# Query and key parts through DRAM by one write and six reads each, a sixth stage, and the mask of four score units on VectorE

### What is the reference?

```python
x = x + tanh(g_xattn) * attention(layernorm(x), ctx_1024, ctx_1024, wq, bq, wk, bk, wv, bv, wo, bo)
x = x + tanh(g_ffn) * moe(layernorm(x), gate_w, expert_w, expert_b, combine_w)

# attention
q = split(query @ wq.T + bq) * HEAD_DIM ** -0.5
k = split(key @ wk.T + bk);  v = split(value @ wv.T + bv)
scores = where(valid, q @ k.T, -inf)              # valid: causal, as a sequence is one block of 128
out = (softmax(scores) @ v) @ wo.T + bo

# moe
probs = softmax(tokens @ gate_w.T)
top2_w, top2_idx = top_k(probs, 2)
expert_out = silu(tokens @ expert_w[e].T + expert_b[e])          # of all e
out = (sum over the two of expert_out * top2_w) @ combine_w.T
```

### Which lines change?

- The parts in DRAM lie as in SBUF (row, part, half, tokens), and each of queries and keys is kept by one write after all three parts are there, where it was six writes, two after each part.
- The stack is read by six reads of 16 rows each for queries and six for keys, in runs of 1 KB, where it was three and three, the first two of the queries' with broadcast, in runs of whole rows.
- The order of heads in QS and KS changes with that, and with it the heads of a unit and the layout of `neg_max`.
- For units 4 to 7 (the second sequence) TensorE no longer adds the mask; VectorE adds it in four `tensor_tensor_reduce` per unit, which also take the maximum.
- The pipeline has six stages, and the order of all engines' steps and the PSUM banks are new. ScalarE changes between its two tables six times in a step rather than twice.

Of the new orders only those of TensorE (without the calls of `turn`) and VectorE are shown.

```diff
-        neg_max = sb("neg_max", [P, 2, KC, 4, 2])
+        neg_max = sb("neg_max", [P, 2, 4, 2, KC])
         max_part = sb("max_part", [P, 2, 2, H], BF16)
         max_row = sb("max_row", [2 * H, 2, P], BF16)
         eT = w_nat[:, 6:6 + NE].rearrange("p u k (g t) -> p u (k g) t", t=P)
+        unused = sb("unused", [P, 2, 4, P])
         inv_sum = sb("inv_sum", [P, KC, P])
         oT = sb("oT", [P, KC, 2, P])
         oT_hi = sb("oT_hi", [P, KC, 2, P], F32R)
@@ -160,24 +161,24 @@
         table = sb("table", [P, 12])
 
         banks = [ctx.enter_context(nc.psum_tensor(f"bank{i}", [P, 512], F32)) for i in range(8)]
-        STAGES = 5
+        STAGES = 6
         X_T = 3
-        QUERIES = 4
-        C_T = 4
+        QUERIES = 3
+        C_T = 3
         KEYS = 4
         VALUES = 3
         O_PROJ = 3
-        X2_T = 3
+        X2_T = 4
         LOGITS = 4
         MIX_T = 4
         COMB = 4
-        S_BANK = [0, 2, 0, 1, 0, 2, 1, 0]
-        T_BANK = [0, 1, 2, 0, 2, 1, 0, 2]
-        E_BANK = [5, 6, 6, 5, 6, 5, 6, 5]
+        S_BANK = [1, 0, 2, 1, 0, 1, 2, 1]
+        T_BANK = [2, 0, 2, 1, 1, 2, 0, 1]
+        E_BANK = [6, 5, 6, 5, 6, 5, 5, 6]
         O_BANK = [7, 7]
-        ROW_BANK = [4, 3]
-        PREP_BANK = [0, 1, 2, 5, 6, 7]
-        MASK_PE = range(8)
+        ROW_BANK = [4, 4]
+        PREP_BANK = [0, 1, 2, 3, 4, 5, 6, 7]
+        MASK_PE = (0, 1, 2, 3)
 
...
-        q_kept_dram = nc.dram_tensor("q_parts", [3, HD, KC, H // KC, 2 * P], BF16)
-        k_kept_dram = nc.dram_tensor("k_parts", [3, HD, KC, H // KC, 2 * P], BF16)
+        q_kept_dram = nc.dram_tensor("q_parts", [P, 3, KC, 2 * P], BF16)
+        k_kept_dram = nc.dram_tensor("k_parts", [P, 3, KC, 2 * P], BF16)
...
 
-            def keep_parts(part, dram, split, kept, stacked, p):
-
-                wait_alone(sp, stacked, 48 * p)
-                for t, value in enumerate((1, 3, 4)):
-                    wait_alone(sp, split, 4 * p + value)
-                    for a in range(KC):
-                        sp.dma_start(dram[t, :, a, :, :].rearrange("d h t -> h d t"), part[:, t, a, :]).then_inc(kept, 16)
-
-            def rows_of(dram):
-                return dram[:].rearrange("n d a h t -> n d (a h t)")
-
             def keep_queries(p):
-                keep_parts(q_part, q_kept_dram, q_split, q_kept, q_stacked, p)
+                wait_alone(sp, q_stacked, 96 * p)
+                wait_alone(sp, q_split, 4 * p + 4)
+                sp.dma_start(q_kept_dram[:], q_part[:]).then_inc(q_kept, 16)
 
             def keep_keys(p):
-                keep_parts(k_part, k_kept_dram, k_split, k_kept, k_stacked, p)
+                wait_alone(sp, k_stacked, 96 * p)
+                wait_alone(sp, k_split, 4 * p + 4)
+                sp.dma_start(k_kept_dram[:], k_part[:]).then_inc(k_kept, 16)
+
+            def stack(dst, dram, order, done):
+
+                for t, n in enumerate(order):
+                    sp.dma_start(dst[t * HD:(t + 1) * HD].rearrange("p (h a) s t -> p h (a s t)", a=KC),
+                                 dram[:].rearrange("(h d) n a t -> n d h (a t)", d=HD)[n]).then_inc(done, 16)
 
             def stack_queries(p):
-
-                wait_alone(sp, q_kept, 96 * p + 96)
+                wait_alone(sp, q_kept, 16 * p + 16)
                 wait_alone(sp, st_done, 8 * p)
-                src = rows_of(q_kept_dram)
-                dst = QS[:].rearrange("p h s t -> p (h s t)")
-                width = H * 2 * P
-                sp.dma_start(dst[0:3 * HD], src[0].unsqueeze(0).broadcast_to([3, HD, width])).then_inc(q_stacked, 16)
-                sp.dma_start(dst[3 * HD:5 * HD], src[1].unsqueeze(0).broadcast_to([2, HD, width])).then_inc(q_stacked, 16)
-                sp.dma_start(dst[5 * HD:6 * HD], src[2]).then_inc(q_stacked, 16)
+                stack(QS, q_kept_dram, (0, 0, 0, 1, 1, 2), q_stacked)
 
             def stack_keys(p):
-
-                wait_alone(sp, k_kept, 96 * p + 96)
+                wait_alone(sp, k_kept, 16 * p + 16)
                 wait_alone(sp, st_done, 8 * p)
-                src = rows_of(k_kept_dram)
-                dst = KS[:].rearrange("p h s t -> p (h s t)")
-                sp.dma_start(dst[0:3 * HD], src.rearrange("n d x -> (n d) x")).then_inc(k_stacked, 16)
-                sp.dma_start(dst[3 * HD:5 * HD], src[0:2].rearrange("n d x -> (n d) x")).then_inc(k_stacked, 16)
-                sp.dma_start(dst[5 * HD:6 * HD], src[0]).then_inc(k_stacked, 16)
+                stack(KS, k_kept_dram, (0, 1, 2, 0, 1, 0), k_stacked)
...
                 if on[0]:
                     load_context(p[0])
                     load_x(p[0])
-                if on[1]:
+                if on[2]:
+                    load_residual(p[2])
+                if on[1]:
+                    keep_queries(p[1])
                     stack_keys(p[1])
-                    keep_queries(p[1])
                     stack_queries(p[1])
-                    stack_maxima(p[1], 0)
                 if on[0]:
                     keep_keys(p[0])
-                    load_residual(p[0])
-                if on[4]:
-                    store(p[4])
-                if on[1]:
+                if on[5]:
+                    store(p[5])
+                if on[1]:
+                    stack_maxima(p[1], 0)
                     stack_maxima(p[1], 1)
...
-                    h = 8 * a + 2 * g + m
+                    h = 4 * g + 2 * m + a
...
+                if on[3]:
+                    scores_T(p[3], 3)
+                    transpose_maxima(p[3], 1)
+                if on[5]:
+                    expert_unit(p[5], 5)
+                if on[3]:
+                    times_v(p[3], 0)
+                if on[2]:
+                    values(p[2])
+                if on[3]:
+                    times_v(p[3], 1)
+                    scores_T(p[3], 4)
+                    scores_T(p[3], 5)
+                if on[5]:
+                    expert_unit(p[5], 6)
+                if on[3]:
+                    scores_T(p[3], 6)
+                    scores_T(p[3], 7)
+                if on[5]:
+                    expert_unit(p[5], 7)
+                if on[4]:
+                    transpose_xn2(p[4])
+                if on[3]:
+                    times_v(p[3], 2)
+                    times_v(p[3], 3)
+                if on[4]:
+                    router_logits(p[4])
+                if on[1]:
+                    transpose_context(p[1])
+                if on[4]:
+                    transpose_logits(p[4])
+                    expert_unit(p[4], 0)
+                    expert_unit(p[4], 1)
+                if on[1]:
+                    keys(p[1])
+                if on[2]:
+                    scores(p[2], 0)
+                    scores(p[2], 1)
+                    scores(p[2], 2)
+                if on[5]:
+                    transpose_mixture(p[5])
+                if on[1]:
+                    transpose_xn(p[1])
+                if on[2]:
+                    scores(p[2], 3)
+                if on[4]:
+                    expert_unit(p[4], 2)
+                if on[2]:
+                    scores(p[2], 4)
+                if on[4]:
+                    expert_unit(p[4], 3)
+                if on[2]:
+                    scores(p[2], 5)
+                    transpose_maxima(p[2], 0)
+                    scores(p[2], 6)
+                if on[1]:
+                    queries(p[1])
+                if on[5]:
+                    combination(p[5])
+                if on[2]:
+                    scores(p[2], 7)
+                if on[3]:
+                    output_projection(p[3])
+                if on[2]:
+                    scores_T(p[2], 0)
+                    scores_T(p[2], 1)
+                if on[4]:
+                    expert_unit(p[4], 4)
+                if on[2]:
+                    scores_T(p[2], 2)
...
-                    last = v.tensor_reduce(neg_max[:, s, a, :, m], bank[:, :].rearrange("p (g t) -> p g t", g=4), AX_X,
+                    last = v.tensor_reduce(neg_max[:, s, :, m, a], bank[:, :].rearrange("p (g t) -> p g t", g=4), AX_X,
                                            ALU.max, negate=True)
                 else:
                     wait_alone(dve, max_ready, 8 * p + u - 1)
                     for g in range(4):
                         last = v.tensor_tensor_reduce(unused[:, u % 2, g, :], bank[:, g * P:(g + 1) * P], causal,
                                                       -1.0, 3.4e38, ALU.add, ALU.min,
-                                                      accum_out=neg_max[:, s, a, g, m:m + 1])
+                                                      accum_out=neg_max[:, s, g, m, a:a + 1])
                 last.then_inc(max_ready, 1)
...
+                if on[4]:
+                    add_residual(p[4])
+                    statistics_2(p[4])
+                if on[5]:
+                    accumulate(p[5], 1)
+                if on[3]:
+                    normalise(p[3], 0)
+                if on[5]:
```

(261 more changed lines are left out.)

268 lines of the change are left out of this document (46 added, 222 removed).

### Where does the old version spend its time?

How to read it: one execution, slowest core, us unless ns; L and a number is a source line. 1 busy time by engine, 2 the same in 40 slices (tenths; PEclk the granted TensorE clock), 3 DMA queues, 4 the chain that set the end, 5 groups by cost and what they waited for, 6 DMA issues and landing times.

```text
span 1757.1 us, 33770 instructions
## 1 busy us (share of the span) xinstructions
PE 1126.4 (64%) x10742; PEld 909.0 (52%) x10742; DVE 974.9 (55%) x1903; ACT 608.1 (35%) x1200; POOL 592.0 (34%) x901
## 2 busy tenths in 40 slices
PE   4455655775656766556765657856557756557757
PEld 4344444654445654445654445644446644446645
DVE  5334546655556655456654566654566655466545
ACT  3223333432234433234432334332334333234334
POOL 2332233432324432324432334432334432334311
PEclk8787888888888988889877889888888888889889
DMA  5221133221232221222211222211222211222200
GB/s 155 73 73 46 46 79 78 68 64 44 59 78 77 67 58 45 65 78 76 64 51 45 77 78 74 65 51 46 76 78 72 66 50 47 77 78 71 54 27 18
DMA packets 106508, 113.83 MB, mean 65 GB/s; under 512 B 14696, under 2 KB 100336, under 8 KB 100336
## 3 DMA queue, kind: packets, MB, share of 16 engines
q1 hardware_dynamic: 106480, 113.47, 24.4%
HBM read 79.35 MB, written 33.55 MB: 64 GB/s over the span
## 4 chain that ended last, share of the span: by engine, by line
DMA 35%; PE 25%; SPq 22%; issue 10%; DVE 6%; ACT 1%; POOL 0%; DVEq 0%; ACTq 0%; POOLq 0%
DMA QS<-q_parts 26%; SPq L364 11%; PE bank L511 11%; DMA q_parts<-q_part 5%; PE bank L453 4%; DMA QS<-max_row 3%; SPq L401 3%; DVE mix L1076 3%; PE bank L464 2%; PE bank L499 2%; PE bank L483 2%; PE bank L467 2%; PE bank L435 2%; DVE neg_max L1025 1%; SPq L382 1%
## 5 line engine op out<-in xcount | busy, mean ns | idle before, releaser
L1025 DVE TENSOR_REDUCE neg_max<-bank 128x4 f32<-128x512 f32 x256 | 168.4, 685 | 506.9 <-PE bank L467 506.2
L464 PE MATMUL bank<-causal_b,ident_b 128*128 128x512 bf16 x256 | 106.8, 417 | 531.9 <-DMA QS<-q_parts 496.8
L808 ACT ACTIVATE act_e<-bank 128x512 f32<-128x512 f32 x256 | 147.9, 591 | 720.3 <-PE bank L511 624.9
L464 PEld LDWEIGHTS bank<-causal_b,ident_b 128*128 128x128 bf16 x256 | 25.0, 98 | 567.6 <-DMA QS<-q_parts 465.3
L1076 DVE SCALAR_TENSOR_TENSOR mix<-act_e,w_tok,mix 128x256 f32<-128x256 f32 x448 | 293.7, 717 | 3.3 <-ACT act_e L808 3.0
L1231 POOL TENSOR_TENSOR xb<-x_res,bo_row 128x512 f32<-128x512 f32 x32 | 40.9, 1279 | 699.0 <-DVE x L1100 699.0
L511 PE MATMUL bank<-ew_hi,x2T_hi 128*128 128x512 f32 x512 | 237.1, 463 | 2.6 <-DVE x2T_lo L952 2.6
L511 PE MATMUL bank<-ew_lo,x2T_hi 128*128 128x512 f32 x512 | 215.7, 421 | 0.0
L511 PE MATMUL bank<-ew_hi,x2T_lo 128*128 128x512 f32 x512 | 215.0, 420 | 0.0
L1279 POOL TENSOR_SCALAR_AFFINE_SELECT w_nat<-w_nat 128x512 f32<-128x512 f32 x256 | 178.1, 723 | 25.8 <-ACT w_nat L791 24.3
L791 ACT ACTIVATE w_nat<-bank 128x512 f32<-128x512 f32 x256 | 144.3, 592 | 26.4 <-PE bank L483 25.4
(11 more groups left out here) (134 smaller groups left out, 2273.1 us busy)
## 6 DMA issues: line engine op xcount, KB each, us to landing
k_parts<-k_part SPq DMA_DIRECT2D x192, 64.0 KB
KS<-k_parts SPq DMA_DIRECT2D x32, 384.0 KB, 4.6
q_parts<-q_part SPq DMA_DIRECT2D x192, 64.0 KB
QS<-q_parts SPq DMA_DIRECT2D x32, 384.0 KB
x_in<-in_x_dram SPq DMA_DIRECT2D x32, 256.0 KB, 2.9
c_in<-in_ctx_dram SPq DMA_DIRECT2D x32, 256.0 KB, 2.8
x_res<-in_x_dram SPq DMA_DIRECT2D x32, 256.0 KB, 2.8
KS<-k_parts SPq DMA_DIRECT2D x32, 256.0 KB, 5.3
```

The lines of the kernel that those rows point to most:

```text
L464: mm(bank[:, :], ident_b[:], causal_b[:].unsqueeze(1).broadcast_to([P, 4, P]), start=True, stop=False)
L808: nc.scalar.activation(act_e[:, e % 4, :, :], banks[E_BANK[e]][:, :].rearrange("p (f c) -> p f c", f=2), ACT.Silu).then_inc(silu_ready, 1)
L1025: last = v.tensor_reduce(neg_max[:, s, a, :, m], bank[:, :].rearrange("p (g t) -> p g t", g=4), AX_X, ALU.max, negate=True)
```

### What were the times without the change?

| | before |
|---|---|
| time, median of 3 runs | 1761.41 us |
| profiled execution, its time | 1759.01 us |
| its span | 1757.1 us |
| TensorE products busy | 1126.4 us (64%) |
| VectorE busy | 974.9 us (55%) |
| ScalarE busy | 608.1 us (35%) |
| GpSimd busy | 592.0 us (34%) |
| mean granted TensorE clock | 0.833 |
| DMA queue of the loop, share of 16 engines | 24.4% |

### What was predicted before the run?

The prediction took TensorE and VectorE, each at about 32 us a step in fixed order with waits between, to bound a 38 us step. 74 us plus 32 steps gives 1290, with unseen waits 1315 us; range 1230 to 1430.

### Faster or slower?

The edit saved 26.7% of the run time.

| | before | after |
|---|---|---|
| time, median | 1759.71 us (4 runs, 1756.86 to 1762.33) | 1291.28 us (4 runs, 1282.83 to 1294.94) |
| ratio, 95% interval | | 0.7331 (0.729 to 0.7373) |
| span of the profiled execution | 1757.1 us | 1293.2 us |
| mean granted TensorE clock | 0.833 | 0.936 |
| a step, from first scores to first scores, mean | 53.1 us | 37.4 us |

The last two lines are read from the timeline, over 12 steps of before and 18 of after. The 54.3 us of the earlier trace rows was one of the longer steps.

What follows compares the result with a forecast made beforehand.

Steps and rivals of the forecast that it cites:

- A hole that the new order covers with work of other pairs: TensorE's wait before the first scores: about 10 us of work from other pairs fills it in each step.
- 11 to 12 us from free buffer to scores: Stack buffer: twelve reads issued at about 0.66 us, 8 us together, the last landing some 3 us later.
- The bare rest of 1 to 3 us: TensorE before the first scores: 1 to 3 us of each step stay without covering work.
- the 15.19 us: Old broadcast reads of queries into QS: they take 15.19 us, after which the scores can start.
- The strongest slower case: Stack reads of 16 rows take 5 us each in turn, step over 80 us, about 2600 us; slower: chance 0.03.
- The clock stays up and gives 2.5 us a step: TensorE after the shortened hole: a sustained clock takes about 2.5 us from its 35.5 us per step.
- four mask products: TensorE's mask work for the second sequence: dropping four products saves about 1 us a step.
- VectorE at 32 us: VectorE per step: 30.2 us plus 1.7 us, as four reductions become sixteen of at least 0.277 us.
- The step and the sum: Whole kernel: a step of about 38 us from two engines at 32 us with waits; 1290 us in all.
- ScalarE, which was to stay below: ScalarE per step: six table switches rather than two, yet its time stays below the step of about 38 us.
- The part outside the steps: Time beside the 31 steps: 74 us, plus one more step in the sum, which counts 32 steps of 38.
- The 25 us added on top for unseen waits: Whole kernel: an addition to the 1290 us for waits the rows can't show, giving 1315 us.

### Why was the prediction right, and where it was not?

**The outcome.** 1315 us was forecast with a range of 1230 to 1430, and 1291 us was measured. The main cause is that TensorE's wait in each step for the stacked queries and keys shrank from 16.6 to 2.7 us. Over the 32 steps these waits add up to 531 us before and 96 us after, which is 435 of the 464 us between the spans of the two traces. Two parts of the change do this about equally: with the new transfers alone (no broadcast reads) the old order took 1479 us, with the new order alone (sixth stage and mask on VectorE included) the old transfers took 1517 us, in one run each, against 1758 for neither and 1291 for both. The savings of 279 and 241 us add up to 520 where both together give 467. The mask on VectorE gives 19 us: with it back on TensorE the kernel took 1310 us.

**A hole that the new order covers with work of other pairs.** Right. About 10 us of TensorE work was forecast behind the stack, and 10.4 us stand there. With the transfers of before kept, the new order alone cut the wait from 16.6 to 9.1 us.

**11 to 12 us from free buffer to scores.** It was 14.0 us, where before it was 25.1. Both sizes in that term were off. Twelve reads were forecast to be issued 0.66 us apart, 8 us together; one issue takes 0.43 us, all twelve 5.5 us. But the last one takes 8.9 us to land and not the 3 us forecast, a figure borrowed from a write of all 128 rows. The stack is 2 x 96 rows of 8 KB, 1.57 MB, and reads of 16 rows go at 128 GB/s: 12.3 us. That rate sets the time, as a run shows in which only the keys' reads changed from 48, 32 and 16 rows to 16 each: 1216 us became 1332. The bare rest of 1 to 3 us still held, at 2.7, partly by luck: the work behind the stack, with short waits in it, covered 11.3 us of the 14 and not 10.

**What the 15.19 us were.** Before, the reads of the queries into the stack were awaited for 15.19 us. The prediction took this as what reads of that size cost and did not ask why. It was a broadcast whose slowest dimension is 3, carried by about 3 of 16 engines (DMA share 0.18). With plain reads of 16 rows in place of the broadcasts and nothing else changed, the kernel before took 1481 us rather than 1758, as fast as with all new transfers. So the transfers' form was priced by accident: 3 us landing stood for an effect that was not named. The strongest slower case, reads of 16 rows at 5 us one after another, did not come about. They do drain one after another, but on all 16 engines and at 1 us each (128 KB at 128 GB/s). Beyond the lost broadcast the new transfers cost time in the new order: with the old layout, writes and key reads, and plain reads for the queries, the kernel took 1216 us against 1291.

**The clock stays up and gives 2.5 us a step.** Wrong. After a hole of 2.7 us the granted clock is 0.57 for 4 us, where behind the long hole of before it was 0.51 for 5.4 us. TensorE's busy time fell by 34.8 us in all, 1.1 us a step, and four mask products at 0.22 us are 0.9 of that, so the clock gave back a few tenths of a microsecond. The mean granted clock still rose from 0.833 to 0.936, but mostly over idle time: TensorE worked in 167 of the 586 us of low clock before, and in 132 of the 165 us after. The forecast came true in the variant that took 1216 us: in the step looked at the hole was 1.2 us, the clock behind it 1.00, and TensorE worked 31.9 us.

**VectorE at 32 us.** It worked 28.4 us a step. Four row maxima less and sixteen masked ones more were forecast as 1.7 us. One masked maximum took 287 ns, near the 277 of the forecast, but neighbouring ones overlap, so the row maxima cost only 1.1 us a step more (202.3 against 168.4 us in all). And VectorE's other work, taken to stay as it was, fell by 85 us in all: the products that add to the mixture took 589 ns on average instead of 717, 55 us less; their first products took 22 us more, and several small operations of the router and the maxima became shorter.

**The step and the sum.** 38 us was forecast, 37.4 measured, but not for the reason given. It was said to come from two engines with 32 us of work each, with waits between. TensorE worked 33.4 us a step and VectorE 28.4, and the step is the chain around the one stack buffer: 14.0 us from the free buffer to the first scores and 23.6 us from there to the last transposed scores, mostly TensorE's work in order. ScalarE, which was to stay below, is busy 24.2 us a step, but the chain goes through one of its table changes, 1.28 us, in each step looked at (4% of the chain). The part outside the steps was forecast at 74 us and one more step, 112 us; it is 1293.2 - 31 x 37.4 = 134 us. The 74 us came from a step of 54.3 us, one of the longer; with the mean of 53.1 it would have been 111 us. The sum of 1290 was near 1293 by luck, through errors that cancel: a step 0.6 us too long over 31 steps, and 22 us too little for filling and draining six stages. The 25 us added on top for unseen waits were the miss against 1291.

**What stays open.** The sixth stage and the new orders of the engines were not tried apart from each other. With all reads of 16 rows, the version with whole rows and twelve writes took 1332 us and the kernel after, with 1 KB runs and two writes, 1291. The two differ in layout, number of writes and order of heads together; which of these gives the 3% was not tried. In the trace of the slower, SyncE is still issuing writes when the buffer comes free. And that the stack's rate goes by the rows in a read was seen with 16 rows against 48, 32 and 16 together; reads of 48 rows alone were not tried.

### What carries over to other kernels?

Look at the DMA share while a long transfer is awaited: 0.18 is about three engines of 16, and here a source with a slowest dimension of 3 gave that. Replace a broadcast by plain reads before reordering anything, and then give each read as many rows as the pattern allows, 48 rather than 16 here. When the wait is hidden behind other work, drive the bare rest down fully, as going from 2.7 to 1.2 us brought back the clock too.

### What did the runs show that was not expected?

- Reads onto 16 rows: 127 to 131 GB/s with the DMA share over 1, in runs of 1 KB and of 8 KB alike, after a first microsecond of up to 270; with reads of 48 and 32 rows among them, 172 to 279 GB/s for 5 us. The keys' reads in the one form or the other made 1332 or 1216 us.
- TensorE's clock: a hole of 2.7 us was followed by 0.57 for 4 us (between its levels of 1.2 and 2.4 GHz, so mostly the lower), a hole of 1.2 us by 1.00. It was no sharp line: in after, holes of 2.2 to 2.7 us were followed by the one or the other, more often by the low clock.
- VectorE's `scalar_tensor_tensor` of the mixture, two of whose inputs are in SBUF, ran from 469 to 1415 ns in after (600 to 1000 us), median 476. Of all 448, the 168 beside which GpSimd did nothing took 467 to 485 ns; 93 took over 600 ns, and all of these lay beside work of GpSimd. Two stretches of after's timeline, VectorE and then GpSimd (start us, us, engine and line, count at the end):

```profile
597.61 2.60 DVE L1066 SCALAR_TENSOR_TENSOR mix<-act_e,w_tok,mix 128x256 f32<-128x256 f32 x4
...
610.55 1.67 DVE L1066 SCALAR_TENSOR_TENSOR mix<-act_e,w_tok,mix 128x256 f32<-128x256 f32 x4
```

```profile
597.57 1.17 POOL L1254 TENSOR_TENSOR q_part<-q_rest,q_part 128x512 bf16<-128x512 f32 x1
...
606.80 0.20 POOL L1218 TENSOR_TENSOR rs<-rs,ve 128x2 f32<-128x2 f32 x1
614.42 0.42 POOL L1278 TENSOR_TENSOR cmp_eq<-cmp_eq,cst 128x128 f32<-128x128 f32 x1 [7.42 <-DVE cmp_eq L1131]
```

Four products take 2.60 us beside GpSimd's work and 1.67 us while GpSimd waits (it has nothing from 607.0 to 614.4). The Trainium skill ("SBUF — State Buffer", section "Who interferes with whom") says that a VectorE instruction with two SBUF inputs contends with a GpSimd instruction that reads SBUF, through a shared read interface. The trace agrees; no run here took the one away from the other.
